# A transformer block with experts on eight cores: the second attention's weights split during the first, other buffer rings, and reordered expert casts

### Which function is being tuned?

```python
x = x + cross_attention(layernorm(x), ctx, Wq, Wk, Wv, Wo)      # 16 heads of 32, 512 context rows
y = layernorm(x) * w + b
q, k = tanh(y @ W_Q) * pi/4, tanh(y @ W_K) * pi/4                # 16 heads, one number each
x = x + (sum over k of causal cos(q - k) * (y @ W_V)) / denominator @ W_O
x = x + gelu(layernorm2(x) @ W1 + b1) @ W2 + b2                  # hidden width 2048
e = argmax(layernorm(x) @ router_w.T + router_b)                # one of 32 experts per row
x = x + relu(relu(layernorm(x) @ E1[e] + b1[e]) @ E2[e] + b2[e])
```

### What was edited?

The split arena is laid out anew: `wV` and `wO` get ranges that no operand of the first attention uses (`wO`'s last two chunks use a range that is free after the last keys and values). ScalarE casts `wo`, `wV` and `wO` between its steps of the first attention, where GpSimd rounded `wo` and most of `wV`; GpSimd makes all their low parts between its normalisations, and VectorE none. The gelu table is loaded right behind the last sine. The MLP's second weights 0 and 1 are lowered by GpSimd, 2 and 3 by VectorE (before: 0 by VectorE, the others by GpSimd). Expert piece 0 is loaded and cast before the MLP; pieces 1 and 2 are cast behind the gelu of group 1, piece 3 behind that of group 2, 4 and 5 behind the last. Loads use other slots and another order.

```diff
-DVE_PIECES = 0, 2, 4, 6, 8, 10, 12, 14
+DVE_PIECES = 2, 3, 4, 6, 8, 10, 12, 14
...
-        wo, wV, wO = at(R, 108, 2, KD, D), at(R, 16, 2, KD, 1024), at(R, 48, 2, 8, D)
+        wo, wV = at(R, 108, 2, KD, D), at(R, 48, 2, KD, 1024)
+        wO_early, wO_late = at(R, 80, 6, 2, D), at(R, 24, 2, 2, D)
...
-        w2 = [at(R, kb, 2, 4, D) for kb in (0, 16, 32, 48)]
-        ex = [at(R, (64, 108, 0, 16, 32, 48)[j % 6], 2, 4, 512) for j in range(len(PIECES))]
+        w2 = [at(R, kb, 2, 4, D) for kb in (0, 108, 16, 32)]
+        ex = [at(R, (64, 48, 0, 108, 16, 32)[j % 6], 2, 4, 512) for j in range(len(PIECES))]
...
-        wO_raw = [slot(5, 4, D), slot(6, 4, D)]
-        w1_raw = [slot(i, KD, 512) for i in (0, 3, 4, 2)]
-        w2_raw = [slot(i, 4, D) for i in (1, 5, 6, 1)]
-        ex_raw = [slot((0, 5, 3, 6, 4, 1, 2)[j % EX_SLOTS], 4, 512) for j in range(len(PIECES))]
+        wO_raw = [slot(1, 4, D), slot(6, 4, D)]
+        w1_raw = [slot(i, KD, 512) for i in (3, 4, 5, 6)]
+        w2_raw = [slot(i, 4, D) for i in (1, 0, 1, 0)]
+        ex_raw = [slot(2 if j < 2 else (1, 0, 2, 3, 4, 5, 6)[(j - 2) % EX_SLOTS], 4, 512) for j in range(len(PIECES))]
...
# SyncE: loads
-            sp.wait_ge(S["wo_lo"], 1)
+            sp.wait_ge(S["wo_lo"], 4)
+            load(wO_raw[0], WO[0], "wO_in0")
+            for i in range(2):
+                sp.wait_ge(S["wV_lo"], 2 * i + 2)
+                load(w1_raw[i], W1[i], f"w1_in{i}")
+            sp.wait_ge(S["s_mm"], 2 * HP)
+            load(w1_raw[2], W1[2], "w1_in2")
+            sp.wait_ge(S["wO_lo"], 6)
             load(w2_raw[0], W2[0], "w2_in0")
...
+            load(w2_raw[1], W2[1], "w2_in1")
+            sp.wait_ge(S["wO_lo"], 8)
+            load(w1_raw[3], W1[3], "w1_in3")
             sp.wait_ge(S["qk_mm"], 1)
...
+            piece(0)
             for i in range(2):
+                sp.wait_ge(S["w2_lo"], i + 1)
+                load(w2_raw[2 + i], W2[2 + i], f"w2_in{2 + i}")
+            sp.wait_ge(*low_of_piece(0))
+            piece(1)
...
+            for i in range(2):
+                sp.wait_ge(S["w2_lo_dve"], i + 1)
+                piece(2 + i)
+            for i in range(MLP_G):
+                if i == 3:
+                    sp.wait_ge(*low_of_piece(1))
+                    piece(4)
+                sp.wait_ge(S["up_mm"], i + 1)
+                piece(5 + i)
+            for j in range(9, len(PIECES)):
+                sp.wait_ge(*low_of_piece(j - EX_SLOTS))
+                piece(j)
...
# GpSimd
-            normalise(0)
-            pool.wait_ge(S["wo_in"], 16)
-            round_to(wo[:, 0], wo_raw).then_inc(S["wo_hi"], 1)
-            pool.wait_ge(S["wo_hi"], 1)
-            low_pieces(wo[:, 1], wo_raw, wo[:, 0], "wo_lo")
-            normalise(1)
-            pool.wait_ge(S["kv_mm"], 16)
-            for k in range(KD - 1):
-                pool.wait_ge(S[f"wV_in{k // 2}"], 16)
-                round_to(wV[:, 0, k], wV_raw[k // 2][:, k % 2]).then_inc(S["wV_hi"], 1)
...
+            normalise(0, (0,))
+            first_out_low((0, 1))
+            normalise(0, (1, 2, 3))
+            first_out_low((2, 3))
+            for k in range(KD):
+                value_low(k)
+            normalise(1, (0,))
+            out_low((4, 5), 1)
+            normalise(1, (1, 2, 3))
+            out_low((0, 1, 2, 3), 2)
+            out_low((6, 7), 3)
             power(1, 1)
             power(2)
             pool.wait_ge(S["a_ok"], 4)
-            for c in range(4):
-                pool.wait_ge(S["wO_hi"], 2)
-                low(wO[:, 1, 4 + c], wO_raw[1][:, c], wO[:, 0, 4 + c]).then_inc(S["wO_lo_pool"], 1)
+            for i in range(2):
+                mlp2_low(i)
...
             power(3)
             pool.wait_ge(S["ln_out"], 8)
-            for i in range(1, MLP_G):
-                mlp2_low(i)
+            for j in range(2):
+                expert_low(j)
...
# ScalarE
+            act.wait_ge(S["wo_in"], 16)
+            a.copy(wo[:, 0], wo_raw).then_inc(S["wo_hi"], 1)
             exps(0, range(4, HP))
...
+            keys_out(1, 0)
+            value_weights_high(0)
+            keys_out(1, 2)
             for n in (0, 2, 4, 6):
                 turned_out(0, n)
+                if n == 0:
+                    value_weights_high(1)
...
+            act.wait_ge(S["wO_in1"], 16)
+            a.copy(wO_early[:, 4:6, 0], wO_raw[1][:, 0:2]).then_inc(S["wO_hi"], 1)
             exps(1, range(4))
             values_out(1, 0)
+            act.wait_ge(S["wO_in0"], 16)
+            a.copy(wO_early[:, 0:4, 0], wO_raw[0]).then_inc(S["wO_hi"], 1)
             exps(1, range(4, HP))
...
+                if n == 2:
+                    act.wait_ge(S["kv_mm"], 16)
+                    a.copy(wO_late[:, :, 0], wO_raw[1][:, 2:4]).then_inc(S["wO_hi"], 1)
...
-            mlp2_high(1, "v2_mm", 2)
-            a.activation(spare[:, 1:2], half_pi, ACT.Gelu_apprx_tanh)
-            affine(1, bank[5], *ln2)
-            mlp2_high(2, "v2_mm", 2)
-            mlp2_high(3, "wo2_mm", 2)
...
+            a.activation(spare[:, 1:2], half_pi, ACT.Gelu_apprx_tanh)
+            mlp2_high(1, "o_mm", 2)
+            for gq in range(4):
+                act.wait_ge(S["hT_mm"], gq + 1)
+                a.copy(hT[:, 0, 2 * gq:2 * gq + 2], HT[gq][:, 0:2 * P].rearrange("p (c q) -> p c q", c=2)).then_inc(S["hT_hi"], 1)
+            expert_high(0)
+            affine(1, bank[5], *ln2)
+            mlp2_high(2, "wo2_mm", 2)
...
+                if gq == 0:
+                    mlp2_high(3, "wo2_mm", 2)
-                for j in ((), (0, 1), (2, 3), (4, 5))[gq]:
+                for j in ((), (1, 2), (3,), (4, 5))[gq]:
                     expert_high(j)
...
# VectorE
-            last_wV_low(0)
...
-            last_wV_low(1)
             values_out(0)
-            for c in range(2):
-                out_weight_low(c)
             for n in range(2):
                 mask_angles(n)
-                out_weight_low(2 + n)
             values_out(1)
...
-            dve.wait_ge(S["w2_hi"], 1)
-            low(w2[0][:, 1], w2_raw[0], w2[0][:, 0]).then_inc(S["w2_lo_dve"], 1)
...
+            mlp2_low(2)
             for gq in range(MLP_G):
                 dve.wait_ge(S["hid_hi"], gq + 1)
                 low(hid[gq][:, 1], hF[:, gq].rearrange("p (c n) -> p c n", c=4), hid[gq][:, 0]).then_inc(S["hid_lo"], 1)
-                if gq in (1, 2):
-                    expert_low(2 * gq - 2)
+                if gq == 0:
+                    mlp2_low(3)
+                elif gq < MLP_G - 1:
+                    expert_low(gq + 1)
```

More of the change, by code:

```diff
@@ L61, in build, with wO @@
         aT = at(R, 104, 2, HG, P)
-        wo, wV, wO = at(R, 108, 2, KD, D), at(R, 16, 2, KD, 1024), at(R, 48, 2, 8, D)
-        yT, hT = at(R, 80, 2, KD, P), at(R, 84, 2, 8, P)
-        Ck, Cq, bd = at(R, 92, 2, P), at(R, 93, 2, SQ), at(R, 96, 2, 4, SQ)
+        wo, wV = at(R, 108, 2, KD, D), at(R, 48, 2, KD, 1024)
+        wO_early, wO_late = at(R, 80, 6, 2, D), at(R, 24, 2, 2, D)
+        def wO(c):
+            return wO_early[:, c] if c < 6 else wO_late[:, c - 6]
+        yT, hT = at(R, 44, 2, KD, P), at(R, 36, 2, 8, P)
+        Ck, Cq, bd = at(R, 32, 2, P), at(R, 33, 2, SQ), at(R, 34, 2, 4, SQ)
         hid = [at(R, 92 + 4 * i, 2, 4, P) for i in range(4)]
-        w2 = [at(R, kb, 2, 4, D) for kb in (0, 16, 32, 48)]
-        ex = [at(R, (64, 108, 0, 16, 32, 48)[j % 6], 2, 4, 512) for j in range(len(PIECES))]
+        w2 = [at(R, kb, 2, 4, D) for kb in (0, 108, 16, 32)]
+        ex = [at(R, (64, 48, 0, 108, 16, 32)[j % 6], 2, 4, 512) for j in range(len(PIECES))]
         oneh = at(R, 90, P)
@@ L129, in build @@
           minus_half_ok ones_ok ln_st ln_mv ln_eps ln_pow ln_out xT_mm xT_ok xb_ok
-          wk_hi wk_lo wv_hi wv_lo y0_hi y0_lo y1_hi y1_lo wo_hi wo_lo wV_hi wV_hi_act wV_lo wV_lo_dve wO_hi wO_lo wO_lo_pool w2_hi w2_lo w2_lo_dve ex_hi ex_lo_dve ex_lo_pool
+          wk_hi wk_lo wv_hi wv_lo y0_hi y0_lo y1_hi y1_lo wo_hi wo_lo wV_hi wV_lo wO_hi wO_lo w2_hi w2_lo w2_lo_dve ex_hi ex_lo_dve ex_lo_pool
           q_mm q_ok kv_mm k_act k_dve v_act v_dve s_mm nmx_ok exp_ok rs_ok norm_ok tr_mm pT_act pT_dve pv_mm aT_hi aT_lo
@@ L135, in build @@
         names += [f"{n}_in{k}" for n, c in (("wk", KC), ("wv", KC), ("y0", KC), ("y1", KC), ("wV", 2), ("wO", 2), ("w1", MLP_G),
-                                            ("w2", MLP_G), ("ex", EX_SLOTS)) for k in range(c)]
+                                            ("w2", MLP_G), ("ex", len(PIECES))) for k in range(c)]
         S = {n: ctx.enter_context(nc.semaphore(n)) for n in names}
@@ L180, in _ @@
             load(wV_raw[1], WV[1], "wV_in1")
-            sp.wait_ge(S["wo_lo"], 1)
+            sp.wait_ge(S["wo_lo"], 4)
[6 more added lines that the diff above has]
+            sp.wait_ge(S["wO_lo"], 6)
             load(w2_raw[0], W2[0], "w2_in0")
-            sp.wait_ge(S["s_mm"], 2 * HP)
@@ L184, in _, with piece @@
-            load(wO_raw[0], WO[0], "wO_in0")
```

(79 more changed lines are left out.)

### What does the profiler show before the change?

One profiled execution on the slowest core, in us unless ns is written; L12 is line 12 of the kernel. 1 busy time (PEld: TensorE's weight loads), 2 busy tenths in 40 slices (PEclk: granted clock), 3 DMA queues, 4 the chain that ended last, 5 costly groups with the idle time before them and its releaser, 6 DMA issues.

```text
span 186.1 us, 3160 instructions; the slowest of 8 cores (177.1 to 186.2 us)
## 1 busy us (share of the span) xinstructions
PE 169.9 (91%) x1256; PEld 138.3 (74%) x1256; DVE 112.7 (61%) x222; ACT 92.0 (49%) x146; POOL 114.8 (62%) x86
## 2 busy tenths in 40 slices
PE   7399999989998998897997999977899999999993
PEld 7278956867675888775987988965777788877772
DVE  0380774524557454899983324747929679779941
ACT  2420726243476348891277576975065677740000
POOL 0010892199225899004808999999597797999200
PEclk9999999999999999999999999999789999999999
DMA  4999999400515009319784399999998994000001
GB/s 128 256 310 294 299 325 348 178 0 4 185 48 190 35 7 324 127 21 370 289 308 166 104 340 342 310 340 326 340 391 299 373 282 169 0 0 4 0 0 56
DMA packets 7118, 36.68 MB, mean 197 GB/s; under 512 B 800, under 2 KB 1312, under 8 KB 3264
## 3 DMA queue, kind: packets, MB, share of 16 engines
q1 hardware_dynamic: 6672, 35.70, 56.0%
q10 hardware_dynamic: 432, 0.79, 1.4%
HBM read 36.22 MB, written 0.26 MB: 196 GB/s over the span
## 4 chain that ended last, share of the span: by engine, by line
PE 45%; DVE 22%; POOL 13%; DMA 9%; ACT 5%; issue 4%; DVEq 0%; POOLq 0%
PE psum L1065 13%; POOL split_arena L222 9%; DVE split_arena L472 8%; PE psum L794 6%; PE psum L796 5%; PE psum L795 5%; DMA plain_arena<-E 5%; DMA plain_arena<-ctxT 3%; DVE split_arena L760 2%; PE psum L861 2%; PE psum L873 2%; PE psum L822 2%; PE psum L827 2%; PE psum L828 2%; POOL split_arena L219 2%
## 5 line engine op out<-in xcount | busy, mean ns | idle before, releaser
L222 POOL TENSOR_TENSOR split_arena<-plain_arena,split_arena 128x512 fp32r<-128x512 f32 (+1 forms) x49 | 89.5, 1859 | 18.3 <-DVE plain_arena L637 11.5
L472 DVE TENSOR_TENSOR split_arena<-plain_arena,split_arena 128x512 fp32r<-128x512 f32 (+2 forms) x31 | 43.1, 1414 | 25.1 <-ACT split_arena L440 11.0
L794 PE MATMUL psum<-split_arena 128*128 128x512 f32 (+1 forms) x120 | 45.7, 381 | 2.7 <-DVE split_arena L472 1.2
L795 PE MATMUL psum<-split_arena 128*128 128x512 f32 (+1 forms) x120 | 43.4, 362 | 0.0
L796 PE MATMUL psum<-split_arena 128*128 128x512 f32 (+1 forms) x120 | 43.4, 362 | 0.0
L432 ACT CAST split_arena<-plain_arena 128x2048 fp32r<-128x2048 f32 x16 | 30.6, 1910 | 12.1 <-PE psum L1065 5.3
L794 PEld LDWEIGHTS psum<-split_arena 128*128 128x128 f32 x120 | 22.6, 188 | 11.5 <-issue 3.2
L796 PEld LDWEIGHTS psum<-split_arena 128*128 128x128 f32 x120 | 22.6, 189 | 3.7
L795 PEld LDWEIGHTS psum<-split_arena 128*128 128x128 f32 x120 | 22.7, 189 | 2.9
L1065 PE MATMUL psum<-split_arena 128*128 128x512 f32 x96 | 24.8, 414 | 0.0
L1065 PEld LDWEIGHTS psum<-split_arena 128*128 128x128 f32 x96 | 18.7, 198 | 4.7 <-issue 0.8
(11 more groups left out here) (118 smaller groups left out, 192.4 us busy)
## 6 DMA issues: line engine op xcount, KB each, us to landing
plain_arena<-E SPq DMA_DIRECT2D x16, 1024.0 KB, 9.1
plain_arena<-W SPq DMA_DIRECT2D x8, 1024.0 KB, 5.9
plain_arena<-WO SPq DMA_DIRECT2D x2, 1024.0 KB, 11.3
plain_arena<-WV SPq DMA_DIRECT2D x2, 1024.0 KB, 10.0
plain_arena<-ctxT SPq DMA_DIRECT2D x6, 256.0 KB, 9.9
plain_arena<-Wq SPq DMA_DIRECT2D x1, 1024.0 KB, 11.1
plain_arena<-Wo SPq DMA_DIRECT2D x1, 1024.0 KB, 15.2
plain_arena<-Wk ACTq DMA_DIRECT2D x3, 256.0 KB, 7.3
```

What stands on the lines that cost most here:

```text
L222: return g.tensor_tensor(dst, src, hi.bitcast(F32), ALU.subtract)
L472: return d.tensor_tensor(dst, src, hi.bitcast(F32), ALU.subtract)
L794: mm(dst, w[1], m[0], start=first, stop=False)
L795: mm(dst, w[0], m[1], start=False, stop=False)
```

### How fast was the old version?

| | |
|---|---|
| time, median of 3 runs | 189.71 us (188.93 to 195.31) |
| profiled execution | 188.19 us, span 186.2 us on its slowest core (177.1 to 186.2) |
| TensorE matmul busy | 169.9 us (91%) |
| VectorE, ScalarE, GpSimd busy | 112.7, 92.0, 114.8 us |
| chain that ended last, by engine | TensorE 45%, VectorE 22%, GpSimd 13%, DMA 9%, ScalarE 5% |
| moved by DMA | 36.68 MB, mean 197 GB/s |

### What happened to the run time?

The edit cost 3.0% of the run time.

The changed kernel took 193.25 us (median of 7 runs; 189.3 us before, median of 7): 1.030 times the time before, 95% interval 1.025 to 1.035. It is slower by about 3%. In some executions of either kernel the cores of a die ran at a lower clock and the time was some per cent longer; the ratio and its interval leave these out.

The account below looks back on a forecast made before the run. TensorE bounds the kernel where it is fed, so only its waits can pay: gains of 4.0 us, less 0.7, 0.7 and 0.2, net 2.4 us, making about 187.0 us, range 184.0 to 190.0.

Parts of the forecast that it names:

- the price of the late piece: Before the router: piece 4, loaded behind pieces 5 to 7, and the next cast can stand before the router's copy; 0.7 us lost.
- worst case: Three 1.9 us casts fall ahead of exponentials or turned copies, piece 4 costs 2 us: 7.7 us against 4.0, 193.4 us.
- The gelu's 2.0 us: Last gelu of the MLP: one cast ahead instead of two, first pieces loaded earlier; 2.0 us of TensorE's 2.22 us wait gained.
- GpSimd's freed power step: Before the second attention: value-weight splits moved into the first attention, so GpSimd starts the power steps sooner; 0.7 us gained.
- The second attention: VectorE loses its weight splits, so the second value half is copied sooner: 0.6 us gained, 0.1 of it given back.
- The gain of 0.8 for VectorE: Ahead of the third norm: VectorE's 3.27 us split of the first MLP weight goes to GpSimd; 0.8 us gained.
- the 0.2 set against GpSimd's longer queue: Before the third norm: GpSimd's longer queue costs 0.2 us.
- the 0.7 us set against it: First attention: ScalarE takes about 9.6 us of casts, in gaps that just hold them; 0.7 us lost.

### Why was the prediction wrong?

It forecast 187.0 us (184.0 to 190.0), a small gain, and the kernel took 193.25: slower by 3%, an outcome to which it gave a chance of 0.11.

**The main cause.** The change makes expert piece 4 (the fifth of the 1 MB pieces of expert weights) land at 130.7 us, and ScalarE's program has the casts of pieces 4 and 5 ahead of the copy of the transposed stream that the router needs. ScalarE idled 9.2 us for the piece, then cast for 3.7 us, and TensorE waited 3.7 to 5.1 us on every core; its granted clock in the 4.3 us behind the gap was 0.50, the lower of its two levels (1.2 of 2.4 GHz). With only those two casts moved behind the copy, the kernel took 188.04 us, 0.995 times the time before (0.989 to 1.000) where the change stood at 1.030. With only the loads changed, so that piece 4 came ahead of pieces 5 to 7 in a slot that is free sooner, the wait was gone too (190.42 us). Neither touches the attentions or the MLP's own work.

**The step that failed: the price of the late piece.** The prediction saw that piece 4 was loaded behind pieces 5 to 7 and that two casts stood ahead of the copy, and gave it 0.7 us (2 us in its worst case). It was worth about 5 us: moving the casts gave back 2.8 us between MLP and router and 2.1 us behind, in the mean over the cores. What was missed is the chain of slot waits. Pieces 0, 1 and 4 use one slot in turn, and GpSimd's subtraction of each must end before the next is loaded. GpSimd came to piece 0 at 96.9 us, behind two MLP weights and the third norm, and took 7.0 us; piece 1 was issued at 104.0 (until then the queue's later loads stood behind it, and nothing moved from 100 us on), landed at 110.3 and was lowered by 117.3; piece 4 then needed 13.4 us behind three others on DMA engines that were full (a busy share of 0.98 to 1.02 in each 5 us from 115 to 135 us). Seen as one chain these lengths add up to 130.7; the order of the links stood in the program.

**The clock was not in the sum.** In a mean over the cores the stretch from the router's matmuls to the end grew from 54.29 to 56.10 us with the same work, and went back to 54.01 us when the casts were moved. Behind the gap the granted clock was 0.50, and in the same place without it 1.00. The Trainium skill (TensorE: Matmul & The Clock Gate, Part 1) gives the array two clocks, 1.2 GHz when it has idled and 2.4 GHz when busy; the trace agrees. The lower clock stood behind the router's wait on all eight cores of the changed kernel, on three of the kernel before, and on none with the casts moved. An estimate from the 4.3 us at 0.50: half of them, 2.1 us, were lost, which is what moving the casts gave back behind the router.

**The gelu's 2.0 us did not come.** The prediction counted on one cast ahead of the MLP's last gelu instead of two. The last gelu did come sooner (119.71 against 120.77 us on the slowest cores), but the third one now stood behind two casts whose pieces landed at 110.3 and 114.4, and VectorE took piece 2's low part ahead of the group's: TensorE waited 3.5 us for the third group, where it had waited 2.2 for the last. Those 2.2 us were one core's, too: over the eight cores of the kernel before, this wait ran from nothing to 4.3 us. In the mean the MLP, up to the filler matmuls behind it, took 29.18 us instead of 27.91. On its own this was no part of the loss. With gelu and low part put ahead of piece 2 the MLP took 2.9 us less, and the kernel took 195.91 us, because the router's copy went on waiting for piece 4. Only with the two casts also moved behind the copy did MLP to router fall under its old length, to 29.51 us from 31.99, and then the stretch behind grew by 1.6 us against the kernel before: the kernel took 188.33 us.

**What held.** GpSimd's freed power step (the reciprocal roots for the second attention's norms): from the end of the first attention to the second's first products took 3.98 us on the slowest core, 4.67 before, the 0.7 us that was forecast. The second attention lost 0.5 us (18.98 to 18.45), as forecast.

**What else was off.** The third norm, ahead of the MLP, was to gain 0.6 us net and lost 0.2 (0.1 in the mean over the cores). The gain of 0.8 for VectorE came: its variance was ready 1.65 us behind the start of the filler matmuls, 2.41 before. But the 0.2 set against GpSimd's longer queue was too small: its two MLP weights took 10.1 us, to 94.35, the bias that it adds next took 1.26 us, and the power step began 1.05 us after the variance was ready. And the first attention lost nothing of the 0.7 us set against it: it ended at 67.69 us in the mean over the cores (67.62 before), and at 65.82 on the earliest (66.21). ScalarE's wait of 2.09 us before an exponential shrank to 0.31 us around its 1.94 us cast, and the exponential still followed VectorE's maximum. So it was luck that the prediction's worst case, 193.4 us, came near the measured time: 5.7 us of its 7.7 were casts in the first attention, which cost nothing. The sum itself has a slip of 0.3 us: 2.4 off the 189.71 measured then is 187.3, not 187.0.

### What carries over to other kernels?

When work is moved off an engine, follow the slot it frees: write down for each load which reader must end first, on which engine, behind what, and add the lengths up to the landing, since an in-order load queue makes one late release hold all that follows. An in-order engine that casts for later stages should not have a cast with an unsure input ahead of an operation on the critical path; move it behind, where its own reader still has time. A wait that looks large in a list of waits may cost nothing while a later one is set by something else: undo the later one first.

### What was not expected of the hardware?

Four GpSimd subtractions of 128x512 took 7.01 us (from 96.93) while VectorE subtracted a whole MLP weight of 1 MB beside them, and 4.99 us (from 112.30) with VectorE idle until 116.34. The Trainium skill (GPSIMD Engine Reference, 1. Specifications) lists GpSimd's SBUF interfaces as shared with VectorE, with contention when VectorE reads two SBUF inputs; these rows agree, 2.0 us for the four. One by one, they show that it is not a general slowing. The first three took 3.73 us together, as long as with VectorE idle; the fourth started inside VectorE's subtraction, took 3.33 us instead of 1.27, and ended 1.13 us behind it:

```profile
99.69 3.12 DVE L508 TENSOR_TENSOR split_arena<-plain_arena,split_arena 128x2048 fp32r<-128x2048 f32 x1 [1.58 <-ACT split_arena L425]
...
100.61 3.33 POOL L238 TENSOR_TENSOR split_arena<-plain_arena,split_arena 128x512 fp32r<-128x512 f32 x1
```

The same came again at 117.25: a GpSimd addition of 128x512 that started inside VectorE's subtraction of 116.34 to 119.43 took 3.31 us and ended 1.13 us behind it. In both, GpSimd's instruction looks as if it had stood still until VectorE's ended; that was read from these rows and not tried by a run. These 2 us are a part of the chain that made piece 4 late.

The reverse shows before the router: VectorE's two centring steps took 0.60 us with GpSimd idle but for its short power step, and 1.85 us in the kernel before, where GpSimd was subtracting; there the second one took 1.35 us and ended 0.14 us behind GpSimd's subtraction. So without the wait for the copy (with the two casts moved behind it) the router stage is shorter than before: 3.15 us from the filler matmuls to the router's, against 4.39, on the slowest cores.
